# Split key and query rows, projection steps among the norms, the causal mask in VectorE's maximum, and SyncE for the max rows

**Trace summary.** One profiled execution on the slowest core, in us unless ns is written; L12 is line 12 of the kernel. 1 busy time (PEld: TensorE's weight loads), 2 busy tenths in 40 slices (PEclk: granted clock), 3 DMA queues, 4 the chain that ended last, 5 costly groups with the idle time before them and its releaser, 6 DMA issues.

```text
span 339.4 us, 5459 instructions; the slowest of 8 cores (335.6 to 339.4 us)
## 1 busy us (share of the span) xinstructions
PE 241.3 (71%) x2232; PEld 155.3 (46%) x2232; DVE 191.3 (56%) x379; ACT 128.9 (38%) x220; POOL 54.3 (16%) x87
## 2 busy tenths in 40 slices
PE   6646509398008506499499699798599999799990
PEld 6334109287004102133144244234377887688890
DVE  1699596485007916369078468996723695121116
ACT  4203340476000056365165465687456511111131
POOL 7100000020000000011011111120017244123311
PEclk9965956879755855599699989999789999999996
DMA  6744000015727933378466500000000000000001
GB/s 154 76 59 98 9 1 2 0 36 143 172 103 187 219 103 93 91 220 246 113 201 200 188 0 2 2 2 1 2 2 3 2 2 0 4 2 0 0 2 62
DMA packets 12850, 23.76 MB, mean 70 GB/s; under 512 B 2904, under 2 KB 8984, under 8 KB 12436
## 3 DMA queue, kind: packets, MB, share of 16 engines
q1 hardware_dynamic: 7476, 11.27, 13.1%
q10 hardware_dynamic: 4672, 11.78, 12.4%
q0 software_dynamic: 672, 0.27, 1.1%
HBM read 20.24 MB, written 3.13 MB: 69 GB/s over the span
## 4 chain that ended last, share of the span: by engine, by line
PE 53%; DMA 17%; DVE 13%; SPq 6%; issue 5%; ACT 4%; ACTq 0%; DVEq 0%
PE psum L1484 17%; DMA q_rows<-q_scratch 8%; PE psum L1129 7%; DMA q_rows<-minus_max_rows 6%; PE psum L1112 6%; PE psum L1537 5%; PE psum L1079 5%; SPq L620 3%; SPq L631 2%; PE psum L537 2%; DMA d_fa_reward_by_group<-in_conv_rows 2%; PE psum L1573 2%; DVE max_partial L1005 2%; ACT probabilities L965 2%; PE psum L548 1%
## 5 line engine op out<-in xcount | busy, mean ns | idle before, releaser
L1005 DVE TENSOR_REDUCE max_partial<-psum 128x1 f32<-128x512 f32 (+2 forms) x112 | 64.6, 625 | 59.0 <-PE psum L1079 50.3
L1079 PE MATMUL psum<-k_rows,q_rows 100*128 100x512 bf16 (+2 forms) x160 | 45.8, 351 | 34.8 <-DMA q_rows<-q_scratch 32.9
L965 ACT ACTIVATE probabilities<-psum 128x1024 f32<-128x1024 f32 (+3 forms) x72 | 50.4, 739 | 44.2 <-PE psum L1112 43.7
L1079 PEld LDWEIGHTS psum<-k_rows,q_rows 100*128 100x128 bf16 x160 | 15.8, 109 | 66.1 <-DVE max_partial L1005 26.6
L1112 PE MATMUL psum<-q_rows,k_rows 103*128 103x512 bf16 (+3 forms) x144 | 34.1, 328 | 14.4 <-DMA q_rows<-minus_max_rows 12.1
L1129 PE MATMUL psum<-probabilities,v_rows 128*32 128x512 f32 (+3 forms) x288 | 29.5, 483 | 0.3 <-ACT probabilities L965 0.2
L1484 PE MATMUL psum<-gelu_low,h_T_rounded 128*128 128x512 f32 x64 | 25.0, 391 | 1.8 <-issue 1.8
L117 POOL TENSOR_TENSOR gated_low<-gated_raw,gated_high 128x512 fp32r<-128x512 f32 x14 | 18.1, 1290 | 51.2 <-ACT gated_high L1321 25.9
L904 POOL TENSOR_SCALAR_AFFINE_SELECT probabilities<-probabilities 128x256 f32<-128x256 f32 x32 | 13.3, 417 | 76.9 <-ACT probabilities L965 76.9
L1484 PE MATMUL psum<-gated_low,h_T_rounded 128*128 128x512 f32 x64 | 25.2, 393 | 0.2 <-issue 0.2
L1484 PE MATMUL psum<-gelu_high,h_T_rounded 128*128 128x512 f32 x64 | 25.0, 390 | 0.0
(11 more groups left out here) (210 smaller groups left out, 444.4 us busy)
## 6 DMA issues: line engine op xcount, KB each, us to landing
h_T_raw<-in_h_T ACTq DMA_DIRECT2D x16, 512.0 KB, 11.9
w_T_raw<-in_w_T ACTq DMA_DIRECT2D x6, 512.0 KB, 15.3
k_rows<-k_scratch SPq DMA_DIRECT2D x4, 444.0 KB
k_scratch<-parts SPq DMA_DIRECT2D x4, 384.0 KB, 5.2
k_rows<-k_scratch SPq DMA_DIRECT2D x4, 296.0 KB
x<-in_x SPq DMA_DIRECT2D x1, 1024.0 KB, 7.7
q_scratch<-parts SPq DMA_DIRECT2D x2, 384.0 KB, 7.9
q_rows<-q_scratch SPq DMA_DIRECT2D x4, 192.0 KB
```

Source lines behind the costliest of these rows:

```text
L965: act.activation(PR[:, gs % RPS, pr, :, off:512], m.ps[:, b0:b0 + 2, off:512], ACT.Exp).then_inc(e_dn, 1)
L1005: v.tensor_reduce(mxp[:, h, tiles, c], bank.rearrange("p (a b) -> p a b", a=number), AX_X, ALU.max).then_inc(red, 1)
L1079: mm = nc.tensor.matmul(m.ps[:, bank, col:col + kn], Q[0:MASKED, HG * n + h, P * i:P * i + P], K[0:MASKED, HG * n + h, k0:k0 + kn], start= ...
```

**Timings so far.**

- measured, median of 3 runs: 343.61 us (341.86 to 345.6)
- the profiled execution: 340.93 us
- its span on the slowest core: 339.4 us (cores 335.6 to 339.4)
- busy: PE, DVE, ACT, POOL: 241.3 (71%), 191.3 (56%), 128.9 (38%), 54.3 us (16%)
- DMA: 12850 packets, 23.76 MB
- chain that ended last: PE 53%, DMA 17%, DVE 13%, issue in SyncE's queue 6%, "issue" 5%, ACT 4%

**Computes.**

```python
def _L0_xattn_ref(x, mem, Wq, Wkv, Wout, bout):
    h, d = 16, dim // 16
    scale = d ** (-0.5)
    q = x @ Wq
    xc = jnp.concatenate((mem, x), axis=1)
    k, v = jnp.split(xc @ Wkv, 2, axis=-1)
    q, k, v = (to_heads(q), to_heads(k), to_heads(v))
    dots = jnp.einsum('bhid,bhjd->bhij', q, k) * scale
    mask = j_idx > i_idx + mem_len
    dots = jnp.where(mask[None, None], -jnp.inf, dots)
    attn = jax.nn.softmax(dots, axis=-1)
    out = jnp.einsum('bhij,bhjd->bhid', attn, v)
    return out @ Wout + bout
...
x = _layernorm(x + _L0_attn_ref(x, ...))
x = _layernorm(x + _L0_xattn_ref(x, ctx_1024, ...))
x = _layernorm(x + _L0_ffn_ref(x, ...))
```

**Modification.** K rows become two tensors: context and tokens 0 to 511 ("early"), and tokens 512 to 1023 ("late"), each with a scratch tensor of its own. The key parts of the early half are written and loaded for groups 0 and 1 before the parts of the late half exist; queries and late keys follow, a DMA for each, and Q's is described in pieces of one head. The writes of the first half of the heads and the loads of groups 0 and 1 now stand in SyncE's queue ahead of the last two writes. Transposes and projections of the first four token tiles come ahead of the transposes of the last four, and the steps that split the parts and copy the values stand among the steps of the norms on ScalarE and VectorE; the low halves of the projection weights are made before the norms. The constant rows of K are set by GpSimd instead of DMAs.

In the maximum pass, the mask matmul that was added to the bank is gone. VectorE adds a mask tile and takes the maximum in one instruction for the four of seven units of a head that need a mask. The max rows are loaded by a DMA of SyncE instead of GpSimd. ScalarE's look at four weight pieces (a sum over the low halves, then a rounding copy) moves from ahead of the exponentials to steps 4 to 7 of group 1. The context steps (key tiles 8 and 9) stay at each group's end.

```diff
-        sp.wait_ge(ones, 2)
-        for o in range(MASKED, MR):
-            sp.dma_start(m.K[o:o + 1, :, :], one_rows[:, :]).then_inc(m.ones_ld, 16)
...
+        for rows in m.K:
+            gp.memset(rows[TR:MR, :, :], 1.0).then_inc(m.ones, 1)
+        gp.wait_ge(m.ones, 1)
+        gp.memset(m.K[0][TR:MR, :, M:CK], 0.0).then_inc(m.ones, 1)
         gp.wait_ge(x_ld, 16)
-        for rows, name, cols in ((m.K, "key_mask_rows", KP), (m.Q, "tile_rows", OWN)):
-            src = bass.AP(a[name].tensor, 0, [[cols, NO], [0, H], [1, cols]])
-            gp.dma_start(rows[TR:MASKED, :, :], src).then_inc(m.mask_ld, 16)
+        gp.wait_ge(m.ones, 3)
+        for rows, name, cols, first, to, n in ((m.K[0], "key_mask_rows", KP, L, 0, CK), (m.K[0], "key_mask_rows", KP, 0, CK, KE - CK),
+                                               (m.K[1], "key_mask_rows", KP, KE - CK, 0, KP - KE), (m.Q, "tile_rows", OWN, 0, 0, OWN)):
+            src = bass.AP(a[name].tensor, first, [[cols, NO], [0, H], [1, n]])
+            gp.dma_start(rows[TR:MASKED, :, to:to + n], src).then_inc(m.fixed_ld, 16)
...
-        for step, *args in ((deviation, 0, 0), (deviation, 0, 1), (deviation, 1, 0), (deviation, 1, 1), (normalise, 0),
-                            (normalise, 1), (deviation, 0, 2), (deviation, 0, 3), (high, 0), (high, 1), (deviation, 1, 2),
-                            (deviation, 1, 3), (normalise, 2), (normalise, 3), (high, 2), (high, 3)):
...
+        first, second, values = m.first_part, m.second_part, m.v_copy
+        for step, *args in ((deviation, 0, 0), (deviation, 0, 1), (first, act, 0), (first, act, 1), (deviation, 1, 0),
+                            (deviation, 1, 1), (values, act, 0), (normalise, 0), (normalise, 1), (second, act, 0),
+                            (second, act, 1), (deviation, 0, 2), (deviation, 0, 3), (values, act, 1), (high, 0), (high, 1),
+                            (first, act, 2), (first, act, 3), (deviation, 1, 2), (deviation, 1, 3), (second, act, 2),
+                            (normalise, 2), (normalise, 3), (second, act, 3), (values, act, 2), (values, act, 3),
+                            (values, act, 4), (values, act, 5), (high, 2), (high, 3)):
...
+        for n, (high, low, raw) in enumerate((m.w, m.c)):
+            v.wait_ge(w_hi, n + 1)
+            split_low(v, high[:, :, :], low[:, :, :], raw[:, :, :]).then_inc(m.wsp, 2)
...
+        rest, third = m.remainder, m.third_part
         for step, *args in ((statistics, 0, 0), (statistics, 0, 1), (centre, 0), (inverse, 0, 0), (centre, 1), (residual, 0),
-                            (inverse, 0, 1), (residual, 1), (shifts, 0), (shifts, 1), (weight_lows,), (statistics, 0, 2),
-                            (statistics, 0, 3), (centre, 2), (inverse, 0, 2), (centre, 3), (residual, 2), (low, 0),
-                            (low, 1), (inverse, 0, 3), (residual, 3), (shifts, 2), (shifts, 3), (low, 2), (low, 3),
-                            (wout_low,)):
+                            (inverse, 0, 1), (residual, 1), (shifts, 0), (shifts, 1), (rest, v, 0), (rest, v, 1),
+                            (statistics, 0, 2), (statistics, 0, 3), (third, v, 0), (third, v, 1), (centre, 2), (inverse, 0, 2),
+                            (centre, 3), (residual, 2), (low, 0), (low, 1), (inverse, 0, 3), (residual, 3), (rest, v, 2),
+                            (shifts, 2), (rest, v, 3), (shifts, 3), (third, v, 2), (third, v, 3), (wout_low,), (low, 2),
+                            (low, 3)):
...
-    plan += [(kind, mt, c0, 512) for mt in range(2) for kind, c0 in (("k", 0), ("q", 0), ("k", 512))]
+    plan = [("c", 0, 0, M), ("c", 1, 0, M), ("k", 0, 0, 512), ("k", 1, 0, 512)]
+    plan += [(kind, mt, c0, 512) for mt in range(2) for kind, c0 in (("q", 0), ("k", 512))]
     UNITS = len(plan)
-    FIRST_HEADS = 5
-    BANK = (4, 5, 0, 1)
+    BANK = (4, 5, 4, 5, 4, 5, 0, 1)
     v_plan = [NT, NT + 1] + list(range(NT))
-    V_BANK = (6, 7, 2, 3)
+    V_BANK = (6, 7)
...
-            sp.dma_start(dram[mt].rearrange("t p l -> p t l")[:, :, k0:k0 + cols], parts[:, n, :, 0:cols]).then_inc(wr[mt], 16)
-        def load(g):
-            mt, heads = g // 2, H // 2
-            sp.wait_ge(wr[mt], 16 * UNITS // 2)
-            hs = slice(HG * g, HG * g + HG)
+                cols = CK
+            sp.dma_start(dram[mt].rearrange("t p l -> p t l")[:, :, k0:k0 + cols], parts[:, n, :, 0:cols]).then_inc(wr[WRITTEN[n]], 16)
+        def load_keys(g, half, written, count):
+            sp.wait_ge(wr[written], 16 * count)
+            rows, dram = m.K[half], m.k_dram[half]
+            cols = rows.shape[2]
             for part, (t, run) in enumerate(TERM_RUNS):
-                rows = slice(DH * t, DH * (t + run))
-                src = bass.AP(m.k_dram.tensor, (mt * 3 + part) * P * KP + HG * (g % 2) * KP,
-                              [[0, run], [heads * KP, DH], [1, HG * KP]])
-                sp.dma_start(m.K[rows, hs, :].rearrange("r h l -> r (h l)"), src).then_inc(m.qk_ld[g], 16)
-                src = bass.AP(m.q_dram.tensor, mt * 3 * P * OWN + HG * (g % 2) * OWN,
-                              [[heads * OWN, DH * run], [1, HG * OWN]])
-                sp.dma_start(m.Q[rows, hs, :].rearrange("r h l -> r (h l)"), src).then_inc(m.qk_ld[g], 16)
-        for n in range(FIRST_HEADS):
+                source = (g // 2 * 3 + part) * P * cols + HG * (g % 2) * cols
+                src = bass.AP(dram.tensor, source, [[0, run], [H // 2 * cols, DH], [1, HG * cols]])
+                sp.dma_start(rows[DH * t:DH * (t + run), HG * g:HG * g + HG, :], src).then_inc(m.qk_ld[g], 16)
+        def load_queries(g, written):
+            sp.wait_ge(wr[written], 16)
+            for t, run in TERM_RUNS:
+                to = m.Q[DH * t:DH * (t + run), HG * g:HG * g + HG, :]
+                src = bass.AP(m.q_dram.tensor, g // 2 * 3 * P * OWN + HG * (g % 2) * OWN,
+                              [[H // 2 * OWN, DH * run], [OWN, HG], [1, OWN]])
+                sp.dma_start(to, src).then_inc(m.qk_ld[g], 16)
+        for n in (0, 1, 2):
             write(n)
-        load(0)
-        for n in range(FIRST_HEADS, UNITS):
+        for g in (0, 1):
+            load_keys(g, 0, 0, 2)
+        write(3)
+        for n in (4, 5):
             write(n)
-        for g in range(1, NG):
-            load(g)
+        for g in (0, 1):
+            load_queries(g, 2)
+            load_keys(g, 1, 3, 1)
+        for n in (6, 7):
+            write(n)
+        for g in (2, 3):
+            load_keys(g, 0, 1, 2)
+            load_queries(g, 4)
+            load_keys(g, 1, 5, 1)
...
-        units += [(h, [(0, 0, 0, 256, True), (256, 0, L, M, False)], slice(0, 1), 0, 1, 256 + M),
-                  (h, [(0, 1, 0, 512, True)], slice(1, 2), 0, 1, 512),
-                  (h, [(0, 2, 0, 512, False)], slice(2, 3), 0, 1, 512),
-                  (h, [(0, 2, 512, 256, True), (256, 2, L, M, False)], slice(2, 3), 1, 1, 256 + M),
-                  (h, [(0, 3, 0, 512, False)], slice(3, 4), 0, 1, 512),
-                  (h, [(0, 3, 512, 512, True)], slice(3, 4), 1, 1, 512),
-                  (h, [(0, 1, L, M, False), (M, 3, L, M, False)], slice(1, 4, 2), 2, 2, M)]
+        units += [(h, [(0, 0, CK, 256), (256, 0, 0, M)], slice(0, 1), 0, 1, 256 + M, 256),
+                  (h, [(0, 1, CK, 512)], slice(1, 2), 0, 1, 512, 0),
+                  (h, [(0, 2, CK, 512)], slice(2, 3), 0, 1, 512, None),
+                  (h, [(0, 2, CK + 512, 256), (256, 2, 0, M)], slice(2, 3), 1, 1, 256 + M, 256),
+                  (h, [(0, 3, CK, 512)], slice(3, 4), 0, 1, 512, None),
+                  (h, [(0, 3, CK + 512, 512)], slice(3, 4), 1, 1, 512, 0),
+                  (h, [(0, 1, 0, M), (M, 3, 0, M)], slice(1, 4, 2), 2, 2, M, None)]
...
+    masked = [m.x1[:, t, :].bitcast(BF16) for t in (1, 3)]
...
+    LOOK_DURING = {(1, si): [ACT_PIECES[si - 4]] for si in range(4, 8)}
...
-        pass
+        for n in range(NG):
+            sp.wait_ge(mt_rd, n + 1)
+            sp.dma_start(Q[MASKED:MR, HG * n:HG * n + HG, :].rearrange("o h (i l) -> o (h i) l", l=P),
+                         MT[:, :]).then_inc(mr[n], 16)
...
-        for i in ACT_PIECES:
-            look(i)
...
+                for i in LOOK_DURING.get((n, si), ()):
+                    look(i)
...
-            h, pieces, tiles, c, number, width = units[u]
+            h, pieces, tiles, c, number, width, mask = units[u]
             v.wait_ge(nat, n * NU + u + 1)
             bank = m.ps[:, bank_of[n * NU + u], 0:number * width]
+            if mask is not None:
+                k = masked_units.index(n * NU + u)
+                if k >= 2:
+                    v.wait_ge(red, masked_units[k - 2] + 1)
+                v.tensor_tensor_reduce(masked[k % 2][:, 0:width], bank, m.mask[:, mask:mask + width], 1.0, LOWEST, ALU.add, ALU.max,
+                                       mxp[:, h, tiles, c]).then_inc(red, 1)
+                return
...
-            for col, i, k0, kn, masked in pieces:
```

(143 more changed lines are left out.)

86 lines of the change are left out of this document (25 added, 61 removed).

**After the run.** Run time went up by 5.4%.

The changed kernel takes 361.64 us (median of 4 runs, 360.89 to 364.81) beside 343.97 us for the kernel before (4 runs too): 1.0535 times as long, with a 95% interval of 1.0449 to 1.0621. It is slower by 5%. On some chips part of the runs fall in a slower state, with a lower granted clock on one half of the chip, and the ratios in this document leave those runs out, so they can differ a little from the quotient of two medians.

The account below looks back on a forecast made before the run. The prediction took waiting for K and Q rows to bound the kernel where the change acts. Its terms, 24 + 6 + 4 - 3, about 31 us of the measured 343.6, gave 312 us, range 296 to 331.

Parts of the forecast that it names:

- near 115: Start of the second pass: max rows near 108 to 112 plus some delay, about 24 us earlier than 139.5.
- an idle queue: Ahead of the last norms: early keys of groups 0 and 1 go out on a DMA queue that is idle then.
- some 60% of group 0's bytes: After the late parts are written: only queries and late keys remain to load, some 60% of group 0's bytes.
- ready near 88: Group 0's rows, before its maximum pass: estimated ready near 88 instead of 104.
- some delay: Max rows in SyncE's queue behind loads of groups 2 and 3, which compete with weights: second pass near 115.
- way to the other side: Max rows queue until about 140, small pieces move slowly, looks and mask additions stall passes: 348 us; chance of slower 0.04.
- Its other parts: Of the 348 us case: small pieces move more slowly, and the looks and mask additions stall the passes.
- group 1's rows come before its pass needs them: Before group 1's maximum pass: its rows, now ahead of the feed-forward weights, are ready before needed; they landed at 129.6 before.
- the groups win 10 us: In the groups: 12.1 us of idle time on max rows shrinks by about half (6), mask matmuls leave TensorE (4).
- give 3 back for the looks: In group 1: ScalarE's four looks, two passes of 1.06 us each, come back inside it, 3 us lost.
- the 24 us of its earlier start: Second pass: begins near 115 instead of 139.5, about 24 us earlier, the largest term of the sum.
- the feed-forward net unchanged: In the feed-forward net, after the groups: no change in time claimed.

**Why the prediction was wrong.**

The change was forecast at 312 us, faster by 31; it measured 361.64 us against 343.97, slower by 5%. The main cause of the loss is the place of the max rows in SyncE's queue. The first max rows were ready at 126.9, were issued at 140.1 behind the loads of groups 2 and 3, and landed at 154.5. With only these rows sent by GpSimd again, and all else as changed, they landed at 132.2 and the kernel took 342.13 us, 0.986 of the kernel before on the same chip, where the changed kernel stands at 1.054 of it. A pair of kernels on one chip shows the same price: with the rows of ones of K loaded by DMAs in both, the kernel took 353.70 us with the max rows in SyncE's queue and 335.96 with GpSimd. These 17.7 us are as much as the whole loss. Moving the loads of groups 2 and 3 behind the first max rows did not help (360.93 us): the first rows had landed by 130.9, but then group 2's rows were awaited, and the second max rows stood behind group 3's loads.

What makes that place so costly is that the loads ahead are slow, and the same slow loads took a good part of the gain that was forecast. Loads that repeat a part of K three or two times kept only about two of 16 DMA engines busy. Issued as loads of 16 rows, with the same bytes in the same order, they left SyncE free at 114.5 instead of 140.1, and the kernel took 331.62 us, 0.957 (0.939 to 0.975) of the kernel before, with the max rows still in SyncE's queue. The kernel before had such loads too, so they do not make the loss by themselves; the change put the max rows behind them.

A smaller cause was not in the sum at all. GpSimd now ran two memsets of 9.05 and 7.01 us. Two VectorE steps, 2.6 us together before, did not end until the first memset had, at 15.6, and the convolution after them had longer gaps of TensorE, with the mask rows' DMAs, which the memsets had delayed, running beside it. Without the memsets the convolution's first copy came at 41.5 instead of 49.3. On one chip, with the max rows by GpSimd in both, taking the memsets out brought 342.13 us to 335.96, 6.2 us. The Trainium skill, in "SBUF — State Buffer", section "Who interferes with whom", says that VectorE in some modes and GpSimd hold one pair of ports by turns, each for a whole instruction. The trace agrees: both steps end within 0.1 us of the first memset's end. Which of the two steps was held isn't told apart.

Set against the forecast's own terms, the second pass began at 154.5 instead of near 115, 39.5 us late; the groups behind it took some 8 us more than forecast, and the feed-forward net 4. That is the distance from 312 to 361.64, to within 3 us. Point by point:

- The prediction let an idle queue take the early keys, so that only some 60% of group 0's bytes would remain and it would be ready near 88. This step failed. The bytes were right, but the queue was not idle when the late parts came: a write of query parts behind the early loads took 12.5 us, where a write on the chain took 4.1 before, and group 0's pass began at 108.6. Even with the memsets gone it began at 102.4, against 103.0 before. The cause is the loads on a few engines (DMA share 0.13 at 47 GB/s). Issued as loads of 16 rows, the write took 3.3 us and group 0's pass began at 95.2, memsets included. I had read the half-idle DMA of the profile before as slow loads that less work would relieve; it was a mix of stretches with most engines at work (share 0.85 from 86 to 92) and stretches with a few (0.25 and 0.35 on either side). The Trainium skill, in "DMA: Bandwidth & Descriptors", section "Why a DMA increments its semaphore by 16 and not by 1", says that a DMA runs on the largest number of engines, up to 16, that divides the outermost dimension above 1 of both sides. The outermost dimension of these sources is the repeat, 3 or 2; the share of 0.13, 2.1 of 16, agrees.
- The prediction saw the max rows stand behind the loads of groups 2 and 3, and allowed some delay for it. The mechanism was named, and the term mis-sized: 13.2 us to be issued and 14.3 in flight, where the forecast of a second pass near 115 left 3 to 7 us for both. The prediction's way to the other side, rows in the queue until about 140 and 348 us, is what happened in this part, and it was given too little weight. Its other parts were small: the masked maximum took 688 ns against 686, with a read of 82 ns behind it, and group 1, which held the looks, took 28.6 us instead of 27.5.
- The prediction had group 1's rows come before its pass needs them. This held: the wait of 13.6 us before its pass is gone.
- The prediction had the groups win 10 us (6 of waits for max rows, 4 of mask matmuls) and give 3 back for the looks. They took 96.6 us instead of 95.7, and 96.1 with both causes undone. Of the 12.1 us of waits from which the 6 were taken, 4.0 lie ahead of the second pass and were already in the 24 us of its earlier start. And the matmuls taken away did not make TensorE's busy time shorter: in the three stretches that still hold maximum passes the granted clock was 0.83 instead of 0.89 to 0.91 (0.82 to 0.87 with both causes undone), and the matmuls of 512 columns of the second pass took 475 ns instead of 438. Why the clock was lower there was not tried, so what ate this gain stays open in part.
- The prediction left the feed-forward net unchanged. It took 4 us more: TensorE stopped for 2.57 us after the first matmul of its second layer. Behind the stop the granted clock was 0.54 to 0.59 for some 4 us, and a matmul took 0.63 us instead of 0.39.

With both causes undone the kernel takes 335.96 us, 0.967 (0.950 to 0.985) of the kernel before: what is left of the change wins some 11 us. No run reached the 31 of the forecast; the loads of 16 rows together with the max rows by GpSimd and without the memsets were not tried.

**What to carry to other kernels.**

A small DMA on which the next stage waits should not stand in a queue behind bulk loads that nobody needs yet: before moving one to another queue, list what that queue will still be issuing at that moment, and how long that takes to drain. A low DMA share with nothing else running can mean that few DMA engines have the work (here 0.13, some two of 16); look at the outermost dimension of the loads before counting their bytes. And count what a change adds on an engine that looked idle: here it was a memset at the start, ahead of everything.

**What the hardware showed that was not expected.**

- The time of GpSimd's memsets went by the elements of one partition: 7 partitions x 10752 took 9.05 us and 128 x 2304 took 2.01 us, 0.84 and 0.87 ns an element.
- The time of one small DMA depended on what was ahead of it in its own queue. The same 12 KB of max rows took 14.3 us behind loads of SyncE, at most 3.5 us from SyncE with nothing ahead, and 6.2 us from GpSimd beside the same loads.
- TensorE's stop in the feed-forward net, and the start behind it, in the timeline of the changed kernel:

```profile
279.08 0.49 PE L1523 MATMUL psum<-gated_low,h_T_rounded 128*128 128x512 f32 x1 [0.22 <-issue]
...
282.15 0.74 PE L1523 MATMUL psum<-gated_high,h_T_rounded 128*128 128x512 f32 x1 [2.57 <-issue]
```

In the kernel before these two follow each other at once. One packet of the instruction queue falls into the stop, the only DMA from 278 to 283; in the kernel before a packet of that queue falls near 263.5, and the matmuls run on. The stop is there, 2.4 to 3.1 us long, in all eight cores of the changed kernel and in every altered kernel; the code ahead of it has 64 matmuls fewer. What makes the stop was not tried and stays open.
